# A weight fill's four pieces written out in one branch, with one register load from a new table

**Profiler page.** The page is one execution under the profiler, slowest core; times in us unless marked ns, Lnnn a source line. Parts: engine busy times, 40 slices in busy tenths (PEclk is TensorE's granted clock), DMA queues, the critical chain, the costliest instruction groups (busy, mean ns, idle before and its releaser), DMA issues.

```text
span 539.3 us, 13019 instructions
## 1 busy us (share of the span) xinstructions
PE 482.7 (90%) x3905; PEld 457.0 (85%) x3906; DVE 312.4 (58%) x486; ACT 311.9 (58%) x595; POOL 207.3 (38%) x351
## 2 busy tenths in 40 slices
PE   7928599999999999999999999999999999984354
PEld 2218499999999999999999999999999999983343
DVE  3698655466437744764377443853774763434866
ACT  5734664575458744854577446844874764457444
POOL 5000434545334445444344454543444543431300
PEclk9967599999999999999999999999999999996659
DMA  7569518115111231151112311151111147543208
GB/s 276 226 243 315 184 40 333 54 45 204 47 40 39 83 151 53 44 194 58 39 39 78 156 54 43 49 204 39 39 39 39 55 141 244 145 118 97 78 24 289
DMA packets 27872, 62.55 MB, mean 116 GB/s; under 512 B 3024, under 2 KB 19920, under 8 KB 26576
## 3 DMA queue, kind: packets, MB, share of 16 engines
q1 hardware_dynamic: 20384, 42.03, 21.9%
q0 software_dynamic: 6912, 18.88, 11.1%
q10 hardware_dynamic: 560, 1.44, 0.7%
HBM read 44.78 MB, written 13.37 MB: 108 GB/s over the span
## 4 chain that ended last, share of the span: by engine, by line
PE 79%; DVE 7%; DMA 6%; ACT 3%; issue 2%; SPq 1%; POOLq 1%; POOL 0%; DVEq 0%; ACTq 0%
PE bank L1135 19%; PE bank L1136 18%; PE bank L1139 18%; PE bank L1162 7%; PE bank L1163 6%; PE bank L1164 6%; DMA stage<-in_w 3%; PE bank L1147 3%; DMA rows<-in_x,take_row 1%; DMA stage<-pair_rows 1%; DVE room L1018 1%; POOLq L53 1%; SPq L346 1%; PE bank L1222 1%; ACT stage L651 1%
## 5 line engine op out<-in xcount | busy, mean ns | idle before, releaser
L602 ACT ACTIVATE bank<-bank,packed_sb 128x256 f32<-128x256 f32 x280 | 113.0, 443 | 146.2 <-PE bank L1139 129.3
L1135 PE MATMUL bank<-h1T_rounded,ring 128*128 128x256 f32 x560 | 139.1, 282 | 1.1 <-DVE h1T_rest L920 1.1
L1136 PE MATMUL bank<-h1T_rounded,ring 128*128 128x256 f32 x560 | 139.0, 281 | 0.0
L920 DVE TENSOR_TENSOR h2T_rest<-bank,h2T_rounded 128x512 fp32r<-128x512 f32 x70 | 46.9, 687 | 104.1 <-ACT h2T_rounded L605 104.1
L1135 PEld LDWEIGHTS bank<-h1T_rounded,ring 128*128 128x128 f32 x560 | 105.5, 188 | 1.5 <-issue 1.5
L1136 PEld LDWEIGHTS bank<-h1T_rounded,ring 128*128 128x128 f32 x560 | 105.4, 188 | 0.0
L499 POOL DMA_INDIRECT pair_rows<-y_both,put_now x70 | 75.9, 1084 | 57.5 <-DVE y_both L945 31.5
L1139 PE MATMUL bank<-h1T_rest,ring 128*128 128x256 f32 x560 | 89.2, 281 | 0.0
L1162 PE MATMUL bank<-ring,h2T_rounded 128*128 128x256 f32 (+1 forms) x280 | 83.0, 296 | 6.6 <-issue 6.6
L483 POOL DMA_INDIRECT rows<-in_x,take_now x72 | 71.3, 990 | 41.2 <-POOL take_now L479 30.2
L691 DVE TENSOR_TENSOR ring<-stage,ring (+1 forms) x60 | 69.6, 1220 | 21.8 <-ACT ring L542 21.8
(11 more groups left out here) (211 smaller groups left out, 702.3 us busy)
## 6 DMA issues: line engine op xcount, KB each, us to landing
stage<-in_w SPq DMA_DIRECT2D x8, 2048.0 KB, 7.4
slot<-in_xT SPq DMA_DIRECT2D x8, 512.0 KB, 9.2
ring<-ring SPq DMA_DIRECT2D x1, 4096.0 KB, 17.6
room<-in_x SPq DMA_DIRECT2D x8, 512.0 KB, 10.8
room<-pair_rows SPq DMA_DIRECT2D x4, 1024.0 KB, 5.6
stage<-pair_rows SPq DMA_DIRECT2D x4, 1024.0 KB, 5.5
out<-room SPq DMA_DIRECT2D x8, 512.0 KB, 3.6
rows<-in_x,take_now POOLq DMA_INDIRECT x72
```

The lines of the kernel that those rows point to most:

```text
L602: last = nc.scalar.activation(part, part, ACT.Relu, bias=bias[:, bass.ds(e * MK + (2 * b + m), 1)])
L920: V.tensor_tensor(dst[1][:, col], psum[b][:, :], dst[0][:, col].bitcast(F32), ALU.subtract).then_inc(ready, 1)
L1135: PE.matmul(dst, rounded, part, start=(k == 0), stop=False)
L1136: PE.matmul(dst, rest, part, start=False, stop=False)
```

**Starting point.**

| what | us |
|---|---|
| time, median of 3 runs | 542.73 (542.2 to 542.79) |
| the profiled execution's own time | 541.4 |
| its span | 539.3 |
| TensorE busy | 482.7 (90%) |
| VectorE busy | 312.4 (58%) |
| ScalarE busy | 311.9 (58%) |
| ScalarE, rounding the pieces (60) | 58.9, 1047 ns each |
| VectorE, subtracting the pieces (60) | 69.6, 1220 ns each |

**Reference program.**

```
gate_w = softmax(rms(x) @ wg_W + wg_b + cond @ gg_W + gg_b);  topk_w, topk_i = top_k(gate_w, 2)
h1 = relu(x @ W1[e] + b1[e])          # 256 -> 512
h2 = relu(h1 @ W2[e] + b2[e])         # 512 -> 512
out_e = h2 @ W3[e] + b3[e]            # 512 -> 256
moe = sum over the two experts of topk_w * out_e
out = x + quantized(moe) @ ternary(weight).T * w_scale * i_scale + bias
```

**Change tried.** A new table `fill_from` holds, for each tile, the piece at which its fill begins, or `FILL * E`, 64, where the tile has no fill. Three more steps on VectorE make it. ScalarE and VectorE load that one value, branch once, and the four pieces stand one after another instead of in loops over registers. ScalarE waits once for the raw weights, and no longer loads the expert's number a second time in a turn. The core of the diff:

```diff
+        def stage_at(done, k):
+
+            return done % (2 * FILL) // FILL * WE + k * CH
+
+        def side_at(side, k):
+
+            return slice(side * SLOT + k * 2 * CH, side * SLOT + k * 2 * CH + CH)
...
-                done = act.value_load(pace_i[0:1, bass.ds(i, 1)], min_val=EC, max_val=FILL * E)
-                goal = act.value_load(pace_i[0:1, bass.ds(i + 1, 1)], min_val=EC, max_val=FILL * E)
-                w3_from = act.value_load(pace_w2[0:1, bass.ds(i + 1, 1)], min_val=EC - W3_PIECES,
-                                         max_val=FILL * E - W3_PIECES)
-                with act.If(done < goal):
-                    with act.Fori(done, w3_from) as piece:
-                        act.wait_ge(raw_ready, piece + 1)
-                        round_chunk(piece, 1 - n % 2)
-                    if later(tile, n, 1):
-                        act.wait_ge(l3_done, i)
-                    with act.Fori(w3_from, goal) as piece:
-                        act.wait_ge(raw_ready, piece + 1)
-                        round_chunk(piece, 1 - n % 2)
+                done = act.value_load(fill_from[0:1, bass.ds(i, 1)], min_val=EC, max_val=FILL * E)
+                with act.If(done < FILL * E):
+                    act.wait_ge(raw_ready, done + EC)
+                    for k in range(EC):
+                        if k == EC - W3_PIECES:
+                            act.wait_ge(l3_done, i)
+                        nc.scalar.activation(ring[:, side_at(1 - n % 2, k)], stage[:, bass.ds(stage_at(done, k), CH)],
+                                             ACT.Copy).then_inc(chunks_rounded, 1)
...
                     fill_some(tile, n)
-                    e = expert(tile, n)
                     hidden(tile, n, e, p_l2, b2_col, l2_done, h2_biased, h2T[0], h2T_rounded)
...
+                step(V.tensor_tensor(tile_x[:, 1:NT - 1], pace[:, 1:NT - 1], pace[:, 2:NT], ALU.is_equal))
+                step(V.tensor_scalar(pace[:, 1:NT], pace[:, 1:NT], float(EC), float(FILL), ALU.mult, ALU.add))
+                step(V.scalar_tensor_tensor(fill_from[:, 1:NT - 1], tile_x[:, 1:NT - 1], float(FILL * E),
+                                            pace[:, 1:NT - 1], ALU.mult, ALU.max))
...
-                done = dve.value_load(pace_i[0:1, bass.ds(i, 1)], min_val=EC, max_val=FILL * E)
-                goal = dve.value_load(pace_i[0:1, bass.ds(i + 1, 1)], min_val=EC, max_val=FILL * E)
-                with dve.If(done < goal):
-                    with dve.Fori(done, goal) as piece:
-                        dve.wait_ge(chunks_rounded, piece + 1)
-                        split(piece, 1 - n % 2)
+                done = dve.value_load(fill_from[0:1, bass.ds(i, 1)], min_val=EC, max_val=FILL * E)
+                with dve.If(done < FILL * E):
+                    for k in range(EC):
+                        rounded = side_at(1 - n % 2, k)
+                        rest = slice(rounded.start + CH, rounded.stop + CH)
+                        dve.wait_ge(chunks_rounded, done + (k + 1))
+                        V.tensor_tensor(ring[:, rest], stage[:, bass.ds(stage_at(done, k), CH)],
+                                        ring[:, rounded].bitcast(F32), ALU.subtract).then_inc(chunks_done, 1)
```

More of the change, by code:

```diff
@@ L190, in moe_ffn @@
         pace_i = sb("pace_i", [P, NT + 1], I32)
+        fill_from = sb("fill_from", [P, NT], I32)
         pace_w1 = sb("pace_w1", [P, NT], I32)
@@ L708, in _ @@
             V.memset(pace_i[:, NT:NT + 1], FILL * E)
+            V.memset(fill_from[:, NT - 1:NT], FILL * E)
             V.memset(pace_w1[:, 0:1], EC - W2_PIECES - W3_PIECES)
```

**After the run.** New time over old: 0.9897, so faster.

The median of four executions each went from 542.47 us to 536.72 us (535.92 to 537.73). The ratio is 0.9897 with a 95% interval of 0.9879 to 0.9916, which is 4.6 to 6.6 us. On a second occasion the ratio was 0.9908 (0.9891 to 0.9925), 541.97 to 537.28 us. The change is faster, by 5.75 us on the first occasion and 4.69 us on the second, where about 2.3 us was forecast.

The account below looks back on a forecast made before the run. TensorE was taken to set the pace in the tile loop, held by some late fills. From 542.7 us, 2.7 for stalls came off and 0.2 for table steps was added: 540.2, taken as 540.4 us, range 538.8 to 542.5.

Parts of the forecast that it names:

- the size of the stalls: Third layer's first matmul on TensorE: five stalls, 2.0 us idle between 130 and 435 us, plus about 0.7 us earlier, all gone.
- Which engine: Fills on ScalarE and splits on VectorE: both lose two of three register loads and loop control, so fills end earlier.
- How much earlier: Idle time before fills (ScalarE 1.8 us each) and splits (VectorE 1.6): about half goes, fills end some 0.8 us earlier.
- The start: Before the tables, three dependent VectorE steps cost 0.7 us together; TensorE's 0.81 us wait for gathered rows absorbs nearly all.
- The sum: Whole kernel: 542.7 - 2.7 + 0.2 = 540.2 us, taken as 540.4 because a stall or two may stay.

**Why the prediction was wrong in its size.**

**The main cause.** VectorE's entry into a fill, two register loads and a loop's set-up, ended last; ScalarE's rounded pieces, which the waits name, were ready before it. With VectorE's part of the change alone the kernel took 537.26 us against 541.84 us for the kernel before, and the time that TensorE's turns lost fell from 5.13 to 0.46 us; with ScalarE's part alone it took 542.75 us, and 4.87 us stayed lost. In the fill that was read, one register load fewer on VectorE shortened the idle time before the split by 0.71 us, and writing out the pieces by 0.45 us.

**The step that failed: the size of the stalls.** The prediction took 2.0 us of idle TensorE time from the waits between 130 and 435 us, added 0.7 us for earlier fills, and made the gain 2.7 us. The direction and the mechanism, a late h2T_rest (the rest of layer two's result, which VectorE writes behind its split) holding the third layer, were right. The sum of the idle rows was near: besides the five stalls there is one of 0.4 us before 130 us and one of 0.32 us behind 435. But the turns themselves lost 5.13 us, and 4.66 of that came back. A stalled turn shows 0.42 us of idle before its matmul and is 0.65 us longer than the others, from first transpose to first transpose (12.48 against 11.83 us). The rest is hidden in the busy time of the matmuls before the wait: the four transposes are drawn 0.60 us long, while in an undisturbed turn the next matmul starts 0.36 us after the first of them. The Trainium skill, page "Perfetto Trace Analysis", section "Per-engine timelines", says that the profiler estimates a TensorE instruction's end, so that its length is a model and not a measurement; the trace agrees, by that 0.24 us a stall. The idle rows also missed losses too short to leave one: turns of 11.95 to 11.98 us stood in front of three of the long ones.

The better figure was at hand: the weight loads of the same line sat idle 3.0 us before the same five stalls, 0.63 us in the one that was read, and the five turns with these stalls were together 3.14 us longer than five of 11.83 us. The prediction quoted the 3.0 us and reckoned with the 2.0.

**Which engine.** The prediction named ScalarE's and VectorE's savings side by side and let both end the fill earlier. Only VectorE's saving shortened the turns. It also said that VectorE loses two of three register loads, as ScalarE does; VectorE had two and lost one. The waits gave VectorE's 1.6 us to ScalarE, though the first rounded piece had been ready for 1.8 us; the time was VectorE's own loads and loop.

**How much earlier.** About half of the idle time before a fill, some 0.8 us, was expected to go. VectorE's went from 1.61 to 0.46 us, which is 1.15 us, and ScalarE's from 1.84 to 0.36. All stalls of the fills went, as was said. That the size mattered is seen from the smaller steps: 0.71 us from one load fewer left 1.48 us lost in the turns, and 0.45 us from the written-out pieces left 1.97 us.

**The start.** The three table steps were to take 0.7 us on VectorE and to cost 0.2 us, the rest hidden behind the wait for gathered rows. The 0.7 us was right: from VectorE's first table of registers' values to its next work behind them it took 0.51 us before, and 1.20 to 1.21 us in each of the seven traced executions of kernels with the steps. The wait did shrink, from 0.81 to 0.18 us in the profiled execution. What the steps cost the whole stays open: counted from VectorE's first write of the rows to gather, which stands ahead of the steps, the third turn's transposes began after 25.79 us before and after 25.52 to 26.37 us in the seven. The later ones go with a lower clock: TensorE's mean granted clock between 64 and 80 us was 0.93 before and in the two executions at 25.52 and 25.59 us, and 0.84 to 0.91 in the other five, at 26.01 to 26.37 (1.00 is the 2.4 GHz level, and a mean below it has time at 1.2 GHz in it). Ahead of that stretch TensorE had waited 4.15 us for VectorE's part of the token tables before, 4.53 and 4.58 in the two, and 5.06 to 5.07 in the five. Whether the steps bring about the lower clock was not tried.

**The sum.** 4.66 us from the turns agree with the second comparison of the same two kernels, 541.97 to 537.28 us, and lie at the low end of the first, 4.6 to 6.6 us. In the profiled pair the spans differ by only 3.6 us, since the third turn began 1.22 us later after the change (78.31 against 79.53 us). ScalarE's part does not explain the 1.1 us by which the first median went further: beside VectorE's part alone the whole change was 0.84 us slower, with overlapping intervals. No run explains the 1.1 us; the interval of the first comparison takes it in.

**What to carry to other kernels.**

Size a stall on TensorE from the start of one turn to the start of the next, not from the idle time in front of a matmul: the drawn length of the matmuls ahead hid over a third of each stall here (0.24 of 0.65 us). Before crediting the engine that a wait names, compare when its result was ready with when the waiter began; if it had been ready for long, look at the waiter's own register loads, branches and loop control. An engine that is busy 58% of the time can still set the pace in a few turns, and there 0.7 us of register load is worth as much as a whole vector operation (0.69 us).

**What the runs showed of the hardware that was not expected.**

A register load on VectorE takes 0.30 us in its own record, and leaving one out took 0.71 us off the idle time before a split; four written-out pieces instead of a loop took off 0.45 us more.

GpSimd's scatters became longer though nothing of them was changed. From the page of the kernel before, then of after:

```profile
L499 POOL DMA_INDIRECT pair_rows<-y_both,put_now x70 | 75.9, 1084 | 57.5 <-DVE y_both L945 31.5
```

```profile
L508 POOL DMA_INDIRECT pair_rows<-y_both,put_now x70 | 90.9, 1299 | 56.4 <-DVE y_both L955 30.9
```

From 1084 to 1299 ns each. GpSimd's busy time between 130 and 435 us was 139.7 us before, 139.6 with ScalarE's part alone, 152.8 with VectorE's part alone and 153.4 with the whole change, so it goes with VectorE's part. It also goes with how early the split is: it was 139.6 us with the split 0.45 us earlier (two loads, pieces written out) and 152.2 with it 0.71 us earlier (one load, loop kept). In a turn without a fill the two scatters took 1.02 and 0.98 us before and after the change. In the fill that was read they took 1.02 and 1.46 us before, when the split began during the first of them, and 1.66 and 1.93 us after, when it had begun 0.46 us ahead of the first. Why a split lengthens a scatter was not tried; it cost TensorE no wait between 130 and 435 us.
